# Expert part of a MoE kernel: the pipeline step becomes a tile of 256 rows instead of a block of 128

## What was changed

The step of the expert part's pipeline is now the tile of 256 rows. TensorE makes the up products of the tile's two blocks one behind the other, four transposes of x into one bank, eight of h into two banks (one per block), and both down products into the two halves of one bank. The eviction of x and that of y take 512 columns at once, those of the up product and of h stay one per block. `xe`, `ids` and `y` are rings of four tiles. The two scatters of a tile are issued together once its y is there. `raw`, the buffers of the weight load, now share their memory with `relu`, `h` and `y`. `in_order` keeps its step, counted in tiles. Lines that only space the code are left out here.

```diff
@@ -35,9 +35,7 @@
 CAP = TOK + ROWS
 IDLE = E * CAP
 NT = 2 * TOK // ROWS + E
-BLOCKS = NB * NT
-DEEP = 8
-RING = DEEP // NB
+RING = 4
 ROW = D + 1
 EPS = 1e-5
 LINE = T + S - 1
...
                    (WQ1, "L1_xattn_wq"), (WK1, "L1_xattn_wk"), (WV1, "L1_xattn_wv"), (WO1, "L1_xattn_wo"))
...
@@ -236,16 +233,21 @@
         up_lo = sb2("up_lo", [P, E, NK * HID], F32R)
         down_hi = sb2("down_hi", [P, E, NH * D], F32R)
         down_lo = sb2("down_lo", [P, E, NH * D], F32R)
-        raw = [sb2(f"raw{i}", [P, 1024]) for i in range(4)]
         xe = [sb2(f"xe{i}", [P, NB, ROW]) for i in range(RING)]
-        ids = [sb2(f"ids{i}", [P, 1], U32) for i in range(DEEP)]
-        xt_hi = [sb2(f"xt_hi{i}", [P, NK, P], F32R) for i in range(2)]
-        xt_lo = [sb2(f"xt_lo{i}", [P, NK, P], F32R) for i in range(2)]
-        relu = [sb2(f"relu{i}", [P, HID]) for i in range(2)]
-        h = [sb2(f"h{i}", [P, HID]) for i in range(2)]
-        ht_hi = [sb2(f"ht_hi{i}", [P, NH, P], F32R) for i in range(2)]
-        ht_lo = [sb2(f"ht_lo{i}", [P, NH, P], F32R) for i in range(2)]
-        y = [sb2(f"y{i}", [P, D]) for i in range(DEEP)]
+        ids = [sb2(f"ids{i}", [P, NB], U32) for i in range(RING)]
+        xt_hi = [sb2(f"xt_hi{i}", [P, NK, ROWS], F32R) for i in range(2)]
+        xt_lo = [sb2(f"xt_lo{i}", [P, NK, ROWS], F32R) for i in range(2)]
+        ht_hi = [[sb2(f"ht_hi{i}{b}", [P, NH, P], F32R) for b in range(NB)] for i in range(2)]
+        ht_lo = [[sb2(f"ht_lo{i}{b}", [P, NH, P], F32R) for b in range(NB)] for i in range(2)]
+        loading = ExitStack()
+        raw = [sbuf(loading, f"raw{i}", [P, 1024]) for i in range(4)]
+        loading.close()
+        relu = [sb2(f"relu{b}", [P, HID]) for b in range(NB)]
+        h = [[sb2(f"h{i}{b}", [P, HID]) for b in range(NB)] for i in range(2)]
+        y = [sb2(f"y{i}", [P, NB, D]) for i in range(RING)]
+        bank_x, bank_y, bank_ht = bankA, bankB, (bankC[:], sc[:, 4])
         def passes(hi_a, lo_a, hi_b, lo_b):
             return ((hi_a, hi_b), (lo_a, hi_b), (hi_a, lo_b))
...
@@ -498,15 +498,16 @@
             x_turn(0, 0)
             up(0, 0)
             x_turn(0, 1)
-            for j in range(DEEP):
+            for j in range(RING):
                 step(0, j)
-            with fori(0, BLOCKS // DEEP - 2) as k:
-                for j in range(DEEP, 2 * DEEP):
+            with fori(0, NT // RING - 2) as k:
+                for j in range(RING, 2 * RING):
                     step(k, j)
-            k = BLOCKS // DEEP - 2
-            for j in range(DEEP, 2 * DEEP):
-                step(k, j, 2 * DEEP)
-            down(k, 2 * DEEP - 1)
+            k = NT // RING - 2
+            for j in range(RING, 2 * RING):
+                step(k, j, 2 * RING)
+            down(k, 2 * RING - 1)
         block = keep.enter_context(nc.Block())
...
@@ -621,8 +622,8 @@
             def load(k, i):
                 if i >= RING:
-                    sp.wait_ge(sem("xe_used"), k * DEEP + NB * (i - RING + 1))
-                    sp.wait_ge(sem("ids_ready"), k * DEEP + NB * (i - RING + 1))
+                    sp.wait_ge(sem("xe_used"), k * RING + (i - RING + 1))
+                    sp.wait_ge(sem("ids_ready"), k * RING + (i - RING + 1))
                 carrier(sp)
                 row = sp.value_load(tile_table[0:1, bass.ds(k * RING + i, 1)], min_val=0, max_val=IDLE)
                 sp.dma_start(xe[i % RING][:], sorted_rows[bass.ds(row, ROWS), :].rearrange("(b p) d -> p b d", p=P))\
...
@@ -759,16 +760,16 @@
             pool.wait_ge(sem("acc_zero"), 16)
             for u in range(2):
                 pool.wait_ge(sem(f"x_out{u}"), 16 * PAIRS)
-            with pool.Fori(0, BLOCKS // DEEP) as k:
-                for j in range(DEEP):
-                    pool.wait_ge(sem("y_ready"), k * DEEP + (j + 1))
-                    pool.wait_ge(sem("ids_ready"), k * DEEP + (j + 1))
-                    if j % NB == 0:
-                        pool.wait_ge(sem("added"), k * (DEEP * 16) + j * 16)
+            with pool.Fori(0, NT // RING) as k:
+                for j in range(RING):
+                    pool.wait_ge(sem("y_ready"), k * RING + (j + 1))
+                    pool.wait_ge(sem("ids_ready"), k * RING + (j + 1))
+                    pool.wait_ge(sem("added"), k * (RING * NB * 16) + j * (NB * 16))
                     carrier(pool)
-                    pool.indirect_dma_start(out=acc, out_offset=bass.IndirectOffsetOnAxis(ap=ids[j][:], axis=0),
-                                            in_=y[j][:], in_offset=None, compute_op=ALU.add).then_inc(sem("added"), 16)
-            pool.wait_ge(sem("added"), BLOCKS * 16)
+                    for b in range(NB):
+                        pool.indirect_dma_start(out=acc, out_offset=bass.IndirectOffsetOnAxis(ap=ids[j][:, b:b + 1], axis=0),
+                                                in_=y[j][:, b], in_offset=None, compute_op=ALU.add).then_inc(sem("added"), 16)
+            pool.wait_ge(sem("added"), NT * NB * 16)
         @block.scalar
@@ -856,23 +857,27 @@
             def xt_part(k, j):
-                act.wait_ge(sem("xe_used"), k * DEEP + (j + 1))
-                act.activation(xt_hi[j % 2][:].rearrange("p k t -> p (k t)"), sc[:, j % 2, 0:D], ACT.Copy).then_inc(sem("xt_hi_ready"), 1)
+                act.wait_ge(sem("xe_used"), k * RING + (j + 1))
+                act.activation(xt_hi[j % 2][:].rearrange("p k t -> p (k t)"), bank_x[:], ACT.Copy).then_inc(sem("xt_hi_ready"), 1)
             def up_part(k, j):
-                act.wait_ge(sem("up_done"), k * DEEP + (j + 1))
-                act.activation(relu[j % 2][:], sc[:, 2 + j % 2, :], ACT.Relu).then_inc(sem("relu_ready"), 1)
+                for b in range(NB):
+                    act.wait_ge(sem("up_done"), k * (NB * RING) + (NB * j + b + 1))
+                    act.activation(relu[b][:], sc[:, NB * (j % 2) + b, :], ACT.Relu).then_inc(sem("relu_ready"), 1)
+            def ht_part(k, j):
+                for b in range(NB):
+                    act.wait_ge(sem("ht_done"), k * (NB * RING) + (NB * j + b + 1))
+                    act.activation(ht_hi[j % 2][b][:].rearrange("p k t -> p (k t)"), bank_ht[b], ACT.Copy).then_inc(sem("ht_hi_ready"), 1)
             def down_part(k, j):
-                act.wait_ge(sem("down_done"), k * DEEP + (j + 1))
-                if j >= DEEP:
-                    act.wait_ge(sem("added"), k * (DEEP * 16) + ((j - DEEP) // NB + 1) * NB * 16)
-                act.activation(y[j % DEEP][:], (bankA, bankB)[j % 2][:, 0:D], ACT.Copy, scale=gates[:, 3:4]).then_inc(sem("y_ready"), 1)
-
-            def ht_part(k, j):
-                act.wait_ge(sem("ht_done"), k * DEEP + (j + 1))
-                act.activation(ht_hi[j % 2][:].rearrange("p k t -> p (k t)"), bank_ht[j % 2], ACT.Copy).then_inc(sem("ht_hi_ready"), 1)
-
+                act.wait_ge(sem("down_done"), k * RING + (j + 1))
+                if j >= RING:
+                    act.wait_ge(sem("added"), k * (RING * NB * 16) + (j - RING + 1) * (NB * 16))
+                act.activation(y[j % RING][:].rearrange("p b d -> p (b d)"), bank_y[:], ACT.Copy, scale=gates[:, 3:4]).then_inc(sem("y_ready"), 1)
             in_order(act.Fori, up_part, xt_part, down_part, ht_part)
@@ -1091,27 +1096,30 @@
                     .then_inc(sem("part_lo"), 1)
             def xt_part(k, j):
-                dve.wait_ge(sem("xe_used"), k * DEEP + (j + 1))
-                if j >= DEEP:
-                    dve.wait_ge(sem("added"), k * (DEEP * 16) + ((j - DEEP) // NB + 1) * NB * 16)
-                dve.tensor_copy(ids[j % DEEP][:], xe[j // NB % RING][:, j % NB, D:ROW]).then_inc(sem("ids_ready"), 1)
-                dve.wait_ge(sem("xt_hi_ready"), k * DEEP + (j + 1))
-                dve.tensor_tensor(xt_lo[j % 2][:].rearrange("p k t -> p (k t)"), sc[:, j % 2, 0:D],
+                dve.wait_ge(sem("xe_used"), k * RING + (j + 1))
+                if j >= RING:
+                    dve.wait_ge(sem("added"), k * (RING * NB * 16) + (j - RING + 1) * (NB * 16))
+                dve.tensor_copy(ids[j % RING][:], xe[j % RING][:, :, D]).then_inc(sem("ids_ready"), 1)
+                dve.wait_ge(sem("xt_hi_ready"), k * RING + (j + 1))
+                dve.tensor_tensor(xt_lo[j % 2][:].rearrange("p k t -> p (k t)"), bank_x[:],
                                   xt_hi[j % 2][:].rearrange("p k t -> p (k t)"), ALU.subtract).then_inc(sem("xt_lo_ready"), 1)
             def up_part(k, j):
-                dve.wait_ge(sem("relu_ready"), k * DEEP + (j + 1))
-                dve.scalar_tensor_tensor(out=h[j % 2][:], in0=sc[:, 2 + j % 2, :], scalar=0.0, in1=relu[j % 2][:], op0=ALU.max, op1=ALU.mult)\
-                   .then_inc(sem("h_ready"), 1)
+                for b in range(NB):
+                    dve.wait_ge(sem("relu_ready"), k * (NB * RING) + (NB * j + b + 1))
+                    dve.scalar_tensor_tensor(out=h[j % 2][b][:], in0=sc[:, NB * (j % 2) + b, :], scalar=0.0, in1=relu[b][:], op0=ALU.max, op1=ALU.mult)\
```

(59 more changed lines are left out.)

## The program it belongs to

```python
x = x + tanh(g_xattn[0]) * xattn0(layernorm(x), ctx)
x = x + tanh(g_ffn[0]) * fourier(layernorm(x))
x = x + tanh(g_xattn[1]) * xattn1(layernorm(x), ctx)
x = x + tanh(g_ffn[1]) * moe(layernorm(x))

def moe(x, gate_w, w_up, w_down, expert_bias):     # 8 experts, top 2, hidden 512
    xf = x.reshape(-1, 256)
    scores = sigmoid(xf @ gate_w.T)
    _, sel = top_k(scores + expert_bias, 2)
    top_scores = take_along_axis(scores, sel, axis=-1)
    for e in range(8):
        w_t = sum(where(sel == e, top_scores, 0.0), axis=-1)
        h = square(relu((xf * w_t[:, None]) @ w_up[e].T))
        out += h @ w_down[e].T
```

## The kernel as it stood

| | |
|---|---|
| time, median of 3 runs | 2031.67 us |
| the profiled execution | 2035.56 us, span 2033.7 us |
| share of the span busy: PE, PEld, DVE, ACT, POOL | 87%, 73%, 53%, 35%, 37% |
| expert products, `bank<-down_*` | 174.4 + 162.2 + 161.5 us of matmuls, 576 each |
| expert products, `scores<-up_*` | 122.6 + 114.2 + 113.8 us of matmuls, 288 each |
| scatters, `out<-y,ids` | 144, busy 224.5 us, idle before them 354.6 us |
| from 1500 to 1990 us | PE busy 484.64 of 490 us, granted clock 1.00, DMA engines 45% busy |
| chain from 1985 us to the end | PE 56%, DMA `out<-y,ids` 16.0%, issue 8.7%, POOL 7.3% |

### One profiled run, no edit

How to read it: one execution, slowest core, us unless ns; L and a number is a source line. 1 busy time by engine, 2 the same in 40 slices (tenths; PEclk the granted TensorE clock), 3 DMA queues, 4 the chain that set the end, 5 groups by cost and what they waited for, 6 DMA issues and landing times.

```text
span 2033.7 us, 42655 instructions
## 1 busy us (share of the span) xinstructions
PE 1768.0 (87%) x13746; PEld 1488.1 (73%) x13747; DVE 1075.9 (53%) x2925; ACT 710.2 (35%) x1401; POOL 747.1 (37%) x1021
## 2 busy tenths in 40 slices
PE   5798998989989899898998989986079999999997
PEld 3687776777768777787777777775068888888886
DVE  2465556565555555555555655554444444444443
ACT  1232323323233232332323323232245555554553
POOL 3133334333343333333233343332324444444344
PEclk9899999999999999999999999988589999999999
DMA  3211111101011011110111111110544444444443
GB/s 101 68 23 30 27 27 48 27 24 34 20 48 27 24 27 27 48 23 28 27 27 43 23 32 27 27 35 21 191 97 71 72 71 69 70 72 72 70 72 42
DMA packets 172668, 96.99 MB, mean 48 GB/s; under 512 B 103200, under 2 KB 165792, under 8 KB 172640
## 3 DMA queue, kind: packets, MB, share of 16 engines
q1 hardware_dynamic: 144896, 58.52, 11.8%
q0 software_dynamic: 27744, 38.10, 11.0%
HBM read 44.77 MB, written 46.76 MB: 45 GB/s over the span
## 4 chain that ended last, share of the span: by engine, by line
PE 62%; issue 14%; POOL 7%; DVE 6%; ACT 5%; another core or an unknown queue 2%; DMA 2%; SPq 0%; DVEq 0%; POOLq 0%; ACTq 0%
PE bank L1121 27%; PE scores L1121 11%; PE bank L1177 4%; POOL sorted_rows L744 3%; PE bank L1304 3%; PE scores L1304 3%; PE scores L1364 2%; ACT turned_x L807 2%; PE bank L1364 2%; POOL rstd L682 2%; PE scores L1347 2%; PE scores L1253 1%; ACT routed L847 1%; PE scores L1284 1%
## 5 line engine op out<-in xcount | busy, mean ns | idle before, releaser
L769 POOL DMA_INDIRECT out<-y,ids x144 | 224.5, 1559 | 354.6 <-DMA out<-y,ids 196.2
L984 DVE TENSOR_REDUCE mx<-scores 128x16 f32<-128x1232 f32 x128 | 184.4, 1441 | 219.0 <-PE scores L1232 172.2
L682 POOL TENSOR_TENSOR rstd<-var,half_power 128x2 f32<-128x2 f32 x96 | 67.5, 703 | 538.8 <-DVE var L938 531.6
L1105 DVE SCALAR_TENSOR_TENSOR h<-scores,relu 128x512 f32<-128x512 f32 x144 | 99.6, 692 | 291.4 <-ACT relu L864 239.8
L1121 PE MATMUL bank<-w,turned_x 128*128 128x256 f32 x768 | 214.4, 428 | 38.2 <-ACT turned_x L807 38.1
L807 ACT ACTIVATE turned_x<-bank 128x512 f32<-128x512 f32 x160 | 95.2, 595 | 327.4 <-PE bank L1177 327.4
L1121 PEld LDWEIGHTS bank<-w,turned_x 128*128 128x128 f32 x768 | 153.6, 210 | 74.5 <-ACT turned_x L807 47.6
L744 POOL DMA_INDIRECT sorted_rows<-routed,place x128 | 126.5, 988 | 153.6 <-ACT routed L847 96.8
L1121 PE MATMUL bank<-down_hi,ht_hi 128*128 x576 | 174.4, 303 | 0.1
L1121 PE MATMUL bank<-down_lo,ht_hi 128*128 x576 | 162.2, 282 | 0.0
L1121 PE MATMUL bank<-down_hi,ht_lo 128*128 x576 | 161.5, 280 | 0.0
(11 more groups left out here) (207 smaller groups left out, 4045.3 us busy)
## 6 DMA issues: line engine op xcount, KB each, us to landing
xe<-sorted_rows SPq DMA_DIRECT2D x72, 257.0 KB
x_new<-x_rows SPq DMA_DIRECT2D x32, 256.0 KB, 2.9
out<-x_end SPq DMA_DIRECT2D x32, 256.0 KB, 2.3
raw<-w_up_t SPq DMA_DIRECT2D x8, 512.0 KB, 4.5
raw<-w_down_t SPq DMA_DIRECT2D x8, 512.0 KB, 4.6
ctx<-ctx_t SPq DMA_DIRECT2D x32, 77.0 KB, 2.5
vb<-v_rows SPq DMA_DIRECT2D x64, 38.5 KB
out<-y,ids POOLq DMA_INDIRECT x144
```

Source lines behind the costliest of these rows:

```text
L682: pool.tensor_tensor(rstd[u][:], var[u][:], half_power[:], ALU.pow).then_inc(sem(f"rstd_ready{u}"), 1)
L769: pool.indirect_dma_start(out=acc, out_offset=bass.IndirectOffsetOnAxis(ap=ids[j][:], axis=0), in_=y[j][:], in_offset=None, compute_op=ALU ...
L984: dve.tensor_reduce(mx[u][:, g, :, 0:2 * NC], sc[:, 0:NJ, 0:NC * PK].rearrange("p j (h s) -> p j h s", s=S), AX.X, ALU.max).then_inc(sem(f ...
L1105: dve.scalar_tensor_tensor(out=h[j % 2][:], in0=sc[:, 2 + j % 2, :], scalar=0.0, in1=relu[j % 2][:], op0=ALU.max, op1=ALU.mult)\
```

## Expected

The prediction took TensorE to bound the expert part: 19 us won from seams, less 1 to 2 us for filling and 4 to 6 us at the end, net about 12 us, giving 2020 us, range 2011 to 2029.

## Measured

Slower: a run takes 1.7% more time than it did.

The changed kernel takes 2068.62 us against 2034.60 us for the kernel before, medians of 8 runs each; the ratio is 1.0169, 95% interval 1.0151 to 1.0187. That is 34 us slower, outside the predicted range and on the other side of the kernel before.

A forecast was written before the change was run, and what follows sets the result against it.

The forecast's parts named there:

- TensorE alone sets the pace of the expert part: In the expert part, TensorE's pieces follow each other without a wait; a block takes 3.65 us.
- fewer starts of products save time on TensorE: On TensorE, one up start (0.19 us) and one passage to down products (0.08) saved per tile; 72 tiles, 19 us.
- the end would give back 4 to 6 us: At the kernel's end, scatters of two whole tiles queue behind the last down products, costing 4 to 6 us more.
- the filling of the pipeline: At the pipeline's start, the twice as coarse step costs 1 to 2 us.
- the scatter chain of 6.52 us stays under the new tile of about 7.0 us: In the expert part, a pair of scatters every 6.52 us fits the new tile, but not by much.
- The way to the other side that was named: Second scatter's landing grows, chain takes 7.5 us a tile, GpSimd sets the pace, end near 2045 us; slower: chance 0.11.

## Review

### Why the prediction was wrong

The main cause: VectorE's copy of a tile's row numbers into `ids` waits until the scatters of the tile four back have landed, and the split of x, which the next up product needs, stands behind it. The step became twice as long, and the copy still ran two steps ahead, so that of the ring of four tiles only one tile of time was left between a tile's down products and the up product that needs its scatters landed. Before, at least four blocks lay there, 14.8 us at the 3.71 us that a block took on average from 1500 to 1980 us. The way (y, two scatters, landing, copy, split) takes 8.49 us, a free tile 7.02, and TensorE waits: 53.0 us in all by the page. With that copy and its wait moved two tiles later and nothing else changed in the work, the kernel took 2009.08 us instead of 2068.62 (the kernel before took 2028.24 and 2034.60 us beside them), and a tile 6.94 us. Two tiles in a row take a free tile and the way, 15.5 us in sum: where a tile starts late, the down products ahead of it were done on time, so their scatters have that much head start for the next.

- That TensorE alone sets the pace of the expert part of the old kernel, its pieces following each other without a wait, was only in part so. The timeline shows when the split of x was done and when the weight load of its up product began, first in the old kernel, then with the copy moved:

```profile
1752.37 0.42 DVE L1099 TENSOR_TENSOR xt_lo<-scores,xt_hi 128x256 fp32r<-128x256 f32 x1
...
1753.02 0.19 PEld L1121 LDWEIGHTS scores<-up_hi,xt_hi 128*128 128x128 f32 x1
```

```profile
1758.09 0.68 DVE L1102 TENSOR_TENSOR xt_lo<-bank,xt_hi 128x512 fp32r<-128x512 f32 x1
...
1760.72 0.19 PEld L1130 LDWEIGHTS scores<-up_hi,xt_hi 128*128 128x128 f32 x1
```

In the old kernel 0.23 us lie between them, with the copy moved 1.95. In 99 of the old kernel's 130 up products between 1500 and 1980 us it is 0.26 or less, and 0.24 is what the changed kernel has where TensorE stood waiting for the split (1760.28 to 1760.52). So in the old kernel the split of x came just in time, which points to a loop that held its step as well: up product, relu on ScalarE, h and the split on VectorE, next up product. The list of waits hardly shows it, since the ends of matmuls are modelled and cover such short waits. That this loop costs the old kernel time is not shown: no run changed it alone.

- That fewer starts of products save time on TensorE held, but the term was too small. The prediction took 0.27 us a tile, 0.19 for a start of an up product and 0.08 for a passage to the down products, 19 us in all. From start to start, two blocks of the old kernel take 7.42 us on average (1500 to 1980 us) and a tile with the copy moved 6.93: 0.49 less. Of that, 0.15 lie in the up products, 0.14 between the first down matmul and the next up product, and 0.21 between the turns of x and those of h, which the sum put at nothing. In all, with the copy moved TensorE needs 508.5 us from its first turn of x to its last down matmul (1481.99 to 1990.53) where the old kernel needs 540.3 (1483.18 to 2023.47): 32 us less. What held up the turns of h in the old kernel was not taken apart.
- That the end would give back 4 to 6 us for the scatters of whole tiles was about right: from the last matmul to the end are 10.2 us in the old kernel, 14.8 in the changed one, 4.5 more, and 17.8 with the copy moved. For the filling of the pipeline 1 to 2 us were put in; TensorE's waits for the split of x there are 4.1 us in the old kernel and 4.3 with the copy moved, so that cost did not show as a wait.
- The step that failed is the way in which the scatters were weighed: "the scatter chain of 6.52 us stays under the new tile of about 7.0 us". That compares scatter to scatter, on GpSimd alone, and there it held: a pair takes 6.48 us in the changed kernel. The chain that counted goes back to TensorE, through the reuse of `ids`, and has y's eviction, the hand-over to GpSimd (0.88 us), the copy and the split on top. The diff shows it: the copy for tile j waits for the scatters of tile j-4, and `in_order` runs it in step j-2, right behind the step with the down products of tile j-4. So 8.49 us, and not 6.52, had to fit into a tile of 7.0.
- The way to the other side that was named, a second landing that grows until GpSimd sets the pace, had the place right and the mechanism wrong. The landings did not grow (a pair behind a pair takes 6.48 us, where it took 6.52), and GpSimd idled 336.5 us for y. When a memset on GpSimd ahead of each pair of scatters made its part of the way 1.25 us longer on average, TensorE's expert part grew by 50 us, near the 45 of one such addition per two tiles; an engine that sets every tile's pace would have added 90.
- The wait was also not enough by itself. In the old kernel the same wait, moved to leave two blocks (7.3 us), left the time at 1.0017 of before (0.9998 to 1.0036), since there the first scatter of a tile goes out while the second block is still computed, and only one scatter of 1.56 us follows the last y. It took both halves of the change, the lookahead counted in tiles and the scatters sent in pairs.

The way's longest piece is the landing: the second scatter was issued at 1755.75, its 1.56 us on GpSimd ended at 1757.31, and the landing was seen at 1759.48, 2.17 us later. The Trainium skill, "DMA: Bandwidth & Descriptors", section "Anatomy of one DMA — SWDGE (gpsimd) path", puts a fixed part of about 2.0 us on a transfer issued by GpSimd, most of it waiting until the last write is confirmed. The 2.17 us behind GpSimd's own work are near that; from issue to landing it is 3.73 us in this trace, and that is what the way has to count.

### What to carry to other kernels

When the unit of a pipeline grows, go through every ring and write down, in microseconds, how much time lies between a buffer's last reader and its next writer: the depth, less the lookahead, less the steps by which the reader trails, times the length of a step (here 4 less 2 less 1: one tile of 7.0 us). A ring that keeps its bytes but loses steps of slack can turn a wait that cost nothing into one on the critical path, above all when a DMA's landing is in it and when another engine's needed work stands behind the wait in program order. The remedy need not be memory: write the buffer as late as its reader allows. The Trainium skill, "Perfetto Trace Analysis", section "Optimization Strategy", says that the same gap, repeated on the engine that should be full, can mean that there is no room for the next tile, by the number of buffers or the size of tiles. The 42 waits for the split of x in 490 us were that sign here, and a later write into the same four buffers removed them.

### What was not expected of the hardware

- The loss of a loop that is too long by 1.47 us (8.49 less 7.02) came in two forms. Between 1745 and 1938 us tiles of about 7.02 and 8.49 come in turn; between 1589 and 1736 us every tile waits and takes 7.45 to 8.08. Two together take about 15.5 us either way, so the loss is 1.47 us per two tiles however it is shared.
- A stretch in which TensorE waits costs a little more than the wait: from the first up matmul of a tile to the next turn of x are 2.75 us where TensorE came straight from the down products with the copy moved, and 2.85 where it had stood waiting for the split of x. The 0.10 us lie behind the first matmul (0.33 us to the next start against 0.23): its weight load began 0.12 us ahead of it without a wait, and at most 0.01 us ahead with one.
